# Strassen-type product chain: negations one step earlier in ScalarE's order, added terms ahead in GpSimd's order, the sums in DRAM spread over other outer products

## Chip, cores and metric

The kernel runs on one core of a Trainium2 chip. The metric is the device time of one execution in microseconds (us), the median over several runs. A profile of one execution shows where the time goes.

## What is computed

The reference is a sparse-autoencoder-like pair of matrix products in float32:

```python
f = relu(einsum('bld,ldf->bf', x, W_enc) + b_enc)      # x: 2048 x 2 x 1024, W_enc: 2 x 1024 x 4096
x_hat = einsum('bf,lfd->bld', f, W_dec) + b_dec        # W_dec: 2 x 4096 x 1024
```

With the two layers taken together both products have 2048 rows; the first contracts over 2048 and gives 4096 columns, the second contracts over 4096 and gives 2048 columns.

## The kernel before

**Four passes of seven outer products.** Each product is cut into two passes ("enc", 0), ("enc", 1), ("dec", 0), ("dec", 1), called enc0, enc1, dec0, dec1 here. A pass is a 2x2 block product by a Winograd form of Strassen's method: seven outer products in the order O1, O2, O6, O5, O4, O3, O7, whose left operand (A side, side 0) and right operand (W side, side 1) are quadrants or sums of quadrants (`OUTER`, `RECIPES`). Each outer product is again a 2x2 block product by the same method: seven products at positions 0 to 6, whose operands are blocks "11", "12", "21", "22" or sums of them (S1 to S4, T1 to T4) that VectorE makes in SBUF (`sum_a`, `sum_w`). So there are 28 outer products and 196 products, numbered by `step` (7 x outer product + position). A block is 128 x 2048 float32, 1 MB.

**One product.** Each operand is split into a high part in fp32r (ScalarE, `make_hi`, L545 for A and L548 for W) and a low part (VectorE, L603 and L611), in two chunks per product and a ring of three chunks. TensorE does 24 matmuls of 128x512 per chunk (L712 to L714: hi x hi, hi x lo, lo x hi). ScalarE makes chunk t once TensorE is done with chunk t - 3. Results in PSUM are added into two buffers in SBUF by VectorE (L680) or copied by ScalarE (L559).

**Loading an operand of the next outer product.** SyncE loads the eight blocks for outer product v = u + 1 while u runs (`load`, L378): A11, W11, W12 at position 0; A21, A12, W22 at position 3; A22, W21 at position 4, each group behind waits for VectorE's splits. Where the recipe of an operand has a second quadrant (say S2 = S1 - A11, T2 = R - B12), three things follow for each block:
- ScalarE negates the loaded block in place (`negate`, L576, `scale=-1.0`), at the step that `NEG_AT` gives, behind that step's `make_hi`, evacuation and `finish` work;
- GpSimd issues a DMA that adds the second quadrant onto the block (`add_term`, L445);
- some of these sums are wanted later again, and GpSimd writes them to DRAM (`keep`, L452). VectorE may not overwrite such a block before that store has landed (`wait_kept`).
The eight blocks of O6 in enc0, dec0 and dec1 all take the three steps (A side S2, W side T2); those of O6 in enc1 take them on the W side alone. O5, O4, O3 and O7 take the negation and the added term on one side or both. O1 and O2 take none.

**Sums in DRAM.** S1 = A21 + A22 on the A side and R = B11 + B22 on the W side are made in DRAM, once for each pass: SyncE copies the first quadrant (`copy_pre`, L393), GpSimd adds the second by DMA two steps later (`add_pre`, L479), block by block. The A side has them in enc0, dec0 and dec1, the W side in all four. First users are the added terms of O6 (`w_raw<-w_pre`, `a_raw<-f_sum` in the profile).

**Order.** Every engine's program is written out by hand in a loop over steps, and each waits on semaphores in that order. An engine that waits holds back all that is behind it. GpSimd's order in a step is: `add_pre`, `add_buffers`, the added terms and kept stores, `add_spilled`, `store_onto`. The positions of the eight blocks in ScalarE's and GpSimd's order before the change:

```python
NEG_AT = {(0, "11"): (-1, 2), (1, "11"): (-1, 2), (1, "12"): (-1, 2), (0, "21"): (-1, 4),
          (0, "12"): (-1, 5), (1, "22"): (-1, 5), (0, "22"): (-1, 6), (1, "21"): (-1, 6)}
PRE_STEP = [1] + [((p - 1) * len(OUTER) + O4) * POSITIONS for p in range(1, len(PASSES))]   # 1, 28, 77, 126
```

Of the kernel before, what the change touches and what calls it, by code (L numbers as in the profile page):

```python
# [11 lines left out]
COLS = KT * N  # L12
# [11 lines left out]
O1, O2, O6, O5, O4, O3, O7 = range(7)  # L24
# [103 lines left out]
def counts():  # L128

    first, terms_before, terms, kept, kept_before = {}, {}, {}, {}, {}  # L130
    for side, slots in ((0, A_SLOTS), (1, W_SLOTS)):
        loads, adds, keeps = [0] * slots, [0] * slots, [0] * slots
        for u in range(OUTERS):
# [12 lines left out]

FIRST, TERMS_BEFORE, TERMS, KEPT, KEPT_BEFORE = counts()

NEG_AT = {(0, "11"): (-1, 2), (1, "11"): (-1, 2), (1, "12"): (-1, 2), (0, "21"): (-1, 4),
          (0, "12"): (-1, 5), (1, "22"): (-1, 5), (0, "22"): (-1, 6), (1, "21"): (-1, 6)}  # L150
NEG_ORDER = sorted(((u + NEG_AT[side, b][0]) * POSITIONS + NEG_AT[side, b][1], list(NEG_AT).index((side, b)), u, side, b)
                   for u in range(OUTERS) for side, b in NEG_AT if recipe(u, side)[1][1])
NEG_COUNT = {(u, side, b): i + 1 for i, (_, _, u, side, b) in enumerate(NEG_ORDER)}
# [64 lines left out]
FINISH_ORDER = [job for step in sorted(OUTPUT_AT) for job in OUTPUT_AT[step] if job[1] == FINISH]  # L218
FINISHED = {(u, b, s): (i + 1) * NT for i, (u, how, b, c, s) in enumerate(FINISH_ORDER)}

PRE_PASSES = [[0, 2, 3], [0, 1, 2, 3]]
PRE_STEP = [1] + [((p - 1) * len(OUTER) + O4) * POSITIONS for p in range(1, len(PASSES))]
STEPS = PRODUCTS + 12


def build(nc, xT, w_enc, b_enc, w_dec, b_dec, out):
# [10 lines left out]
    with ExitStack() as ctx:  # L237
# [121 lines left out]
        def pre_terms(p, side, b):  # L359

            u = p * len(OUTER)
            if side == 1:
                return source(u, 1, "R", b), ["B11", "B22"]
            return source(u, 0, "S1", b), ["A21", "A22"]
# [3 lines left out]
        @block.sync  # L368
        def _(sp):
            def load(u, side, b):  # L370
                if u >= OUTERS:
                    return
                name, (term, _, _) = recipe(u, side)
                s = SLOT[side][u][b]
                wait_source(sp, u, side, term, b)
                if KEPT_BEFORE[side, u, b]:
                    sp.wait_ge(kept[side][s], KEPT_BEFORE[side, u, b])
                sp.dma_start(raw[side][:, s, :], source(u, side, term, b)).then_inc(loaded[side][s], 16)  # L378

            def store(u, how, b, c, s):  # L380
                if how == FINISH:
                    sp.wait_ge(finished, FINISHED[u, b, s])
                else:
                    wait_complete(sp, u, b, s)
                i, j = AT[s]
                to = spilled[u // len(OUTER), i, j, :, :] if how == SPILL else result(u, c, s)
                sp.dma_start(to, part(b, s)).then_inc(stored[b][s], 16)

            def copy_pre(p, side, b):
                if p in PRE_PASSES[side]:  # L390
                    to, terms = pre_terms(p, side, b)
                    wait_source(sp, p * len(OUTER), side, terms[0], b)
                    sp.dma_start(to, source(p * len(OUTER), side, terms[0], b)).then_inc(pre_copied[side][b], 16)  # L393

            for side, b in ((0, "11"), (1, "11"), (0, "12"), (1, "21"), (0, "21"), (1, "12"), (1, "22"), (0, "22")):
                load(0, side, b)
            for step in range(STEPS):
                u, pos = divmod(step, POSITIONS)
                v = u + 1
                if pos == 0:  # L400
                    if u >= 1 and v < OUTERS:
                        sp.wait_ge(a_split, chunks(u - 1, 6))
                        sp.wait_ge(w_split, chunks(u - 1, 6))
                    load(v, 0, "11")
                    load(v, 1, "11")
                    load(v, 1, "12")
                if pos == 3 and v < OUTERS:
                    sp.wait_ge(a_summed, SUMS_EACH * u + S4)
                    sp.wait_ge(a_split, chunks(u, 2))
                    load(v, 0, "21")  # L410
                    sp.wait_ge(a_split, chunks(u, 3))
                    load(v, 0, "12")
                    sp.wait_ge(w_split, chunks(u, 3))
                    load(v, 1, "22")
                if pos == 4 and v < OUTERS:
                    sp.wait_ge(a_split, chunks(u, 4))
                    load(v, 0, "22")
                    sp.wait_ge(w_split, chunks(u, 4))
                    load(v, 1, "21")
                for job in OUTPUT_AT.get(step - 1, []):  # L420
                    if job[1] != ONTO:
                        store(*job)
                for p in range(len(PASSES)):
                    if 0 <= step - PRE_STEP[p] < 4:
                        b = A_BLOCKS[step - PRE_STEP[p]]
                        copy_pre(p, 0, b)
                        copy_pre(p, 1, b)
            for b in range(2):
                for s in SUBS:
                    wait_stored(sp, b, s, STORED[OUTERS - 1, b, s])  # L430

        @block.gpsimd
        def _(pool):
# [13 lines left out]
            def keep(u, side, b):  # L447
                if u >= OUTERS or not is_kept(u, side):
                    return
                name = OUTER[u % len(OUTER)][side]  # L450
                wait_loaded(pool, side, u, b)
                pool.dma_start(source(u, side, name, b), slot(side, u, b)).then_inc(kept[side][SLOT[side][u][b]], 16)  # L452
# [19 lines left out]
                pool.dma_start(result(u, c, s), part(b, s), accum_op=ALU.add).then_inc(final_stored[b][s], 16)  # L472

            def add_pre(p, side, b):
                if p in PRE_PASSES[side]:
                    to, terms = pre_terms(p, side, b)
                    wait_source(pool, p * len(OUTER), side, terms[1], b)
                    pool.wait_ge(pre_copied[side][b], 16 * (PRE_PASSES[side].index(p) + 1))
                    pool.dma_start(to, source(p * len(OUTER), side, terms[1], b), accum_op=ALU.add, max_dma_last_dim=4 * COLS).then_inc(pre_added[side][b], 16)  # L479

            for step in range(STEPS):
                u, pos = divmod(step, POSITIONS)
                v = u + 1
                for p in range(len(PASSES)):
                    if 0 <= step - PRE_STEP[p] - 2 < 4:
                        b = A_BLOCKS[step - PRE_STEP[p] - 2]
                        add_pre(p, 0, b)
                        add_pre(p, 1, b)
                q = step - 1
                w, sub = q // POSITIONS, SUB_OF[q % POSITIONS]  # L490
                if 0 <= q < PRODUCTS and LAST_PART[sub] == q % POSITIONS and what(w)[0][0] == "enc" and w % len(OUTER) == O7:
                    add_buffers(w, sub)
                if pos == 2:
                    add_term(v, 0, "11")
                    add_term(v, 1, "11")
                    add_term(v, 1, "12")
                if pos == 4:
                    keep(v, 0, "11")
                    keep(v, 1, "11")
                    keep(v, 1, "12")  # L500
                    add_term(v, 0, "21")
                if pos == 5:
                    add_term(v, 0, "12")
                    add_term(v, 1, "22")
                if pos == 6:
                    keep(v, 0, "21")
                    add_term(v, 0, "22")
                    add_term(v, 1, "21")
                    keep(v, 0, "12")
                    keep(v, 1, "22")  # L510
                if pos == 0 and u > 0:
# [233 lines left out]
```

## Time and profile before

| | us |
|---|---|
| median of 3 runs | 2273.38 (2272.49 to 2273.53) |
| the profiled execution, its own time | 2272.44 |
| its span, first to last instruction | 2270.6 |
| TensorE busy | 2162.0 (95% of the span) |
| VectorE busy | 1775.5 (78%) |
| ScalarE busy | 1141.1 (50%) |
| TensorE's mean granted clock | 0.978 of full speed |

The profile of one execution has a page of totals, and views that are read from the same trace: windows (busy time of each engine, granted TensorE clock and busy share of the 16 DMA engines in a stretch), the chain that ended last (what released what, in order of time), the timeline of one engine, and DMA issues with their time to landing. Times in the views count from the start of the span.

### The profile page before, as it was taken

What the parts mean: (1) busy time and instruction counts of PE and PEld (TensorE: products, weight loads), DVE (VectorE), ACT (ScalarE), POOL (GpSimd) and SP (SyncE); (2) the same over time, 40 slices, a digit from 0 to 9 for tenths busy, and PEclk for the clock granted to TensorE, in tenths of its full rate; (3) what the DMA queues carried; (4) which work ended last, traced back from release to release, by engine and by line L of the source; (5) the groups of instructions that cost most, each with busy time, mean ns of one, the idle gap of its engine ahead of it and who ended that gap; (6) DMA issues with size and microseconds to landing.
All of it is one profiled execution on the core that took longest, in us unless ns stands there. A gap on an engine that the chain in (4) does not pass through costs nothing.

```text
span 2270.6 us, 23155 instructions
## 1 busy us (share of the span) xinstructions
PE 2162.0 (95%) x9408; PEld 1781.2 (78%) x9408; DVE 1775.5 (78%) x1336; ACT 1141.1 (50%) x1125; POOL 172.1 (8%) x216
## 2 busy tenths in 40 slices
PE   8997999999999999999999799986999989999997
PEld 6885888777888888888888688865888867888885
DVE  7767889767878998898679589856777859888983
ACT  4463444555755544356656445643544444444542
POOL 0010001110000000000001000010000010001110
PEclk9998999999999999999999899998999999999998
DMA  9999488997938757986876975998976399588986
GB/s 351 299 313 295 130 238 249 307 312 243 290 142 283 233 168 250 273 286 207 254 268 197 322 201 171 292 281 233 303 204 185 111 314 284 153 231 219 231 189 121
DMA packets 72138, 546.80 MB, mean 241 GB/s; under 512 B 8608, under 2 KB 8608, under 8 KB 8608
## 3 DMA queue, kind: packets, MB, share of 16 engines
q0 software_dynamic: 30528, 222.31, 44.6%
q1 hardware_dynamic: 41216, 322.98, 36.1%
q8 instruction: 75, 1.23, 0.2%
q14 instruction: 31, 0.25, 0.0%
q10 hardware_dynamic: 288, 0.02, 0.0%
HBM read 406.87 MB, written 188.74 MB: 262 GB/s over the span
## 4 chain that ended last, share of the span: by engine, by line
PE 69%; DMA 17%; issue 6%; DVE 5%; ACT 1%; POOL 1%; SPq 0%; POOLq 0%; DVEq 0%; ACTq 0%
PE ps L712 23%; PE ps L713 23%; PE ps L714 23%; DMA w_raw<-w_pre 4%; DMA a_raw<-f_sum 4%; DMA a_raw<-xT 2%; DMA x_sum<-a_raw 2%; DMA a_raw<-f_raw 2%; DMA w_raw<-w_enc 2%; DVE w_lo L611 1%; DVE a_lo L603 1%; DMA a_raw<-x_sum 1%; DMA f_sum<-a_raw 1%; DVE quarter L680 1%; DVE a_raw L632 0%
## 5 line engine op out<-in xcount | busy, mean ns | idle before, releaser
L712 PE MATMUL ps<-a_hi,w_hi 128*128 128x512 f32 x3136 | 1232.4, 393 | 92.2 <-DVE w_lo L611 48.8
L713 PE MATMUL ps<-a_lo,w_hi 128*128 128x512 f32 x3136 | 1229.2, 392 | 0.0
L714 PE MATMUL ps<-a_hi,w_lo 128*128 128x512 f32 x3136 | 1228.4, 392 | 0.0
L545 ACT ACTIVATE a_hi<-a_raw 128x1024 fp32r<-128x1024 f32 x392 | 414.9, 1058 | 775.2 <-PE ps L714 721.0
L712 PEld LDWEIGHTS ps<-a_hi,w_hi 128*128 128x128 f32 x3136 | 594.6, 190 | 224.0 <-issue 100.4
L603 DVE TENSOR_TENSOR a_lo<-a_raw,a_hi 128x1024 fp32r<-128x1024 f32 x392 | 478.2, 1220 | 325.9 <-ACT a_hi L545 325.9
L714 PEld LDWEIGHTS ps<-a_hi,w_lo 128*128 128x128 f32 x3136 | 594.2, 189 | 125.1
L713 PEld LDWEIGHTS ps<-a_lo,w_hi 128*128 128x128 f32 x3136 | 594.6, 190 | 123.4
L548 ACT ACTIVATE w_hi<-w_raw 128x1024 fp32r<-128x1024 f32 x392 | 410.6, 1047 | 226.8 <-DMA w_raw<-w_pre 72.4
L611 DVE TENSOR_TENSOR w_lo<-w_raw,w_hi 128x1024 fp32r<-128x1024 f32 x392 | 477.8, 1219 | 30.8 <-ACT w_hi L548 30.8
L680 DVE TENSOR_TENSOR quarter<-ps,quarter 128x1024 f32<-128x1024 f32 x328 | 390.4, 1218 | 46.1 <-PE ps L714 46.1
L576 ACT ACTIVATE w_raw<-w_raw 128x2048 f32<-128x2048 f32 x64 | 120.2, 1900 | 5.9 <-DMA w_raw<-w_enc 3.3
L620 DVE TENSOR_TENSOR a_raw<-a_raw 128x2048 f32<-128x2048 f32 x28 | 64.0, 2286 | 62.1 <-DMA f_sum<-a_raw 29.9
L559 ACT ACTIVATE quarter<-ps 128x1024 f32<-128x1024 f32 x64 | 65.5, 1027 | 81.0 <-PE ps L714 81.0
L570 ACT ACTIVATE quarter<-quarter,b_enc_cols 128x512 f32<-128x512 f32 x128 | 81.4, 710 | 1.1 <-DVE quarter L680 1.1
L576 ACT ACTIVATE a_raw<-a_raw 128x2048 f32<-128x2048 f32 x36 | 68.4, 1901 | 22.4 <-DMA a_raw<-f_sum 22.4
L627 DVE TENSOR_TENSOR a_raw<-a_raw 128x2048 f32<-128x2048 f32 x28 | 64.0, 2285 | 3.2 <-issue 2.8
L655 DVE TENSOR_TENSOR w_raw<-w_raw 128x2048 f32<-128x2048 f32 x28 | 64.2, 2292 | 1.0
L648 DVE TENSOR_TENSOR w_raw<-w_raw 128x2048 f32<-128x2048 f32 x28 | 64.0, 2285 | 0.0
L634 DVE TENSOR_TENSOR a_raw<-a_raw 128x2048 f32<-128x2048 f32 x28 | 64.0, 2285 | 0.0
L653 DVE TENSOR_TENSOR w_raw<-w_raw 128x2048 f32<-128x2048 f32 x28 | 64.0, 2285 | 0.0
L632 DVE TENSOR_TENSOR a_raw<-a_raw 128x2048 f32<-128x2048 f32 x28 | 64.0, 2285 | 0.0
(24 smaller groups left out, 272.5 us busy)
## 6 DMA issues: line engine op xcount, KB each, us to landing
w_raw<-w_enc SPq DMA_DIRECT2D x48, 1024.0 KB, 15.5
w_raw<-w_dec SPq DMA_DIRECT2D x48, 1024.0 KB, 14.2
a_raw<-f_raw SPq DMA_DIRECT2D x40, 1024.0 KB, 8.8
a_raw<-xT SPq DMA_DIRECT2D x32, 1024.0 KB, 11.8
f_raw<-quarter SPq DMA_DIRECT2D x32, 1024.0 KB, 12.3
x_hat<-quarter POOLq DMA_DIRECT2D x32, 1024.0 KB, 15.0
a_raw<-x_sum SPq DMA_DIRECT2D x24, 1024.0 KB, 11.5
w_raw<-w_enc POOLq DMA_DIRECT2D x24, 1024.0 KB, 13.4
```

The lines of the kernel that those rows point to most:

```text
L545: act.activation(a_hi[:, r, :], slot(0, u, A_OF[pos])[:, cols], ACT.Copy).then_inc(a_hi_made, 1)
L548: act.activation(w_hi[:, r, :], slot(1, u, W_OF[pos])[:, cols], ACT.Copy).then_inc(w_hi_made, 1)
L559: act.activation(part(to, s)[:, cols], ps[q % 2 * PAIRS + n][:, :], ACT.Copy).then_inc(act_evacs, 1)
L570: act.activation(tile, tile, ACT.Relu, bias=b_enc_cols[:, at:at + 1]).then_inc(finished, 1)
L576: act.activation(slot(side, u, b), slot(side, u, b), ACT.Copy, scale=-1.0).then_inc(negated, 1)
L603: dve.tensor_tensor(a_lo[:, r, :], slot(0, u, A_OF[pos])[:, cols], a_hi[:, r, :].bitcast(f32), ALU.subtract).then_inc(a_split, 1)
L611: dve.tensor_tensor(w_lo[:, r, :], slot(1, u, W_OF[pos])[:, cols], w_hi[:, r, :].bitcast(f32), ALU.subtract).then_inc(w_split, 1)
L655: dve.tensor_tensor(b11, b22, b11, ALU.subtract).then_inc(w_summed, 1)
L680: dve.tensor_tensor(part(to, s)[:, cols], ps[q % 2 * PAIRS + n][:, :], part(before, s)[:, cols], ALU.add).then_inc(dve_evacs, 1)
L712: pe.matmul(bank, w_hi[:, r, w], a_hi[:, r, x], start=start, stop=False, skip_group_check=True)
L713: pe.matmul(bank, w_hi[:, r, w], a_lo[:, r, x], start=False, stop=False, skip_group_check=True)
L714: last = pe.matmul(bank, w_lo[:, r, w], a_hi[:, r, x], start=False, stop=stop, skip_group_check=True)
```

## The change

Three edits. (1) Each entry of `NEG_AT` goes one position down, so ScalarE negates a block one product (one step) earlier in its order. (2) In GpSimd's order the added terms go one position down with them; so do the kept stores of A11, W11, W12 and A21, while those of A12 and W22 stay at position 6 and now stand a step behind the added terms of A22 and W21, as those of A22 and W21 stay at position 0 of the next outer product. (3) The sums in DRAM start elsewhere, in steps: W side of pass 1 at 50 to 53 (before 28 to 31); A side of pass 2 at 63, 66, 69, 72 and W side at 64, 67, 70, 73 (before both at 77 to 80); W side of pass 3 at 77, 80, 83, 86 and A side at 112, 115, 118, 121 (before both at 126 to 129). Those of pass 0 stay. The second quadrant is still added two steps behind its copy.

```diff
--- before.py
+++ after.py
@@ -146,8 +146,8 @@
 
 FIRST, TERMS_BEFORE, TERMS, KEPT, KEPT_BEFORE = counts()
 
-NEG_AT = {(0, "11"): (-1, 2), (1, "11"): (-1, 2), (1, "12"): (-1, 2), (0, "21"): (-1, 4),
-          (0, "12"): (-1, 5), (1, "22"): (-1, 5), (0, "22"): (-1, 6), (1, "21"): (-1, 6)}
+NEG_AT = {(0, "11"): (-1, 1), (1, "11"): (-1, 1), (1, "12"): (-1, 1), (0, "21"): (-1, 3),
+          (0, "12"): (-1, 4), (1, "22"): (-1, 4), (0, "22"): (-1, 5), (1, "21"): (-1, 5)}
 NEG_ORDER = sorted(((u + NEG_AT[side, b][0]) * POSITIONS + NEG_AT[side, b][1], list(NEG_AT).index((side, b)), u, side, b)
                    for u in range(OUTERS) for side, b in NEG_AT if recipe(u, side)[1][1])
 NEG_COUNT = {(u, side, b): i + 1 for i, (_, _, u, side, b) in enumerate(NEG_ORDER)}
@@ -218,8 +218,13 @@
 FINISH_ORDER = [job for step in sorted(OUTPUT_AT) for job in OUTPUT_AT[step] if job[1] == FINISH]
 FINISHED = {(u, b, s): (i + 1) * NT for i, (u, how, b, c, s) in enumerate(FINISH_ORDER)}
 
+PRE_STEPS = {(0, 0): (1, 1), (1, 0): (1, 1), (1, 1): (7 * POSITIONS + 1, 1), (0, 2): (9 * POSITIONS, 3),
+             (1, 2): (9 * POSITIONS + 1, 3), (1, 3): (11 * POSITIONS, 3), (0, 3): (16 * POSITIONS, 3)}
 PRE_PASSES = [[0, 2, 3], [0, 1, 2, 3]]
-PRE_STEP = [1] + [((p - 1) * len(OUTER) + O4) * POSITIONS for p in range(1, len(PASSES))]
+PRE_AT = {}
+for (side, p), (first, apart) in PRE_STEPS.items():
+    for i, b in enumerate(A_BLOCKS):
+        PRE_AT.setdefault(first + i * apart, []).append((p, side, b))
 STEPS = PRODUCTS + 12
 
 
@@ -387,10 +392,9 @@
                 sp.dma_start(to, part(b, s)).then_inc(stored[b][s], 16)
 
             def copy_pre(p, side, b):
-                if p in PRE_PASSES[side]:
-                    to, terms = pre_terms(p, side, b)
-                    wait_source(sp, p * len(OUTER), side, terms[0], b)
-                    sp.dma_start(to, source(p * len(OUTER), side, terms[0], b)).then_inc(pre_copied[side][b], 16)
+                to, terms = pre_terms(p, side, b)
+                wait_source(sp, p * len(OUTER), side, terms[0], b)
+                sp.dma_start(to, source(p * len(OUTER), side, terms[0], b)).then_inc(pre_copied[side][b], 16)
 
             for side, b in ((0, "11"), (1, "11"), (0, "12"), (1, "21"), (0, "21"), (1, "12"), (1, "22"), (0, "22")):
                 load(0, side, b)
@@ -420,11 +424,8 @@
                 for job in OUTPUT_AT.get(step - 1, []):
                     if job[1] != ONTO:
                         store(*job)
-                for p in range(len(PASSES)):
-                    if 0 <= step - PRE_STEP[p] < 4:
-                        b = A_BLOCKS[step - PRE_STEP[p]]
-                        copy_pre(p, 0, b)
-                        copy_pre(p, 1, b)
+                for p, side, b in PRE_AT.get(step, []):
+                    copy_pre(p, side, b)
             for b in range(2):
                 for s in SUBS:
                     wait_stored(sp, b, s, STORED[OUTERS - 1, b, s])
@@ -472,40 +473,38 @@
                 pool.dma_start(result(u, c, s), part(b, s), accum_op=ALU.add).then_inc(final_stored[b][s], 16)
 
             def add_pre(p, side, b):
-                if p in PRE_PASSES[side]:
-                    to, terms = pre_terms(p, side, b)
-                    wait_source(pool, p * len(OUTER), side, terms[1], b)
-                    pool.wait_ge(pre_copied[side][b], 16 * (PRE_PASSES[side].index(p) + 1))
-                    pool.dma_start(to, source(p * len(OUTER), side, terms[1], b), accum_op=ALU.add, max_dma_last_dim=4 * COLS).then_inc(pre_added[side][b], 16)
+                to, terms = pre_terms(p, side, b)
+                more = source(p * len(OUTER), side, terms[1], b)
+                wait_source(pool, p * len(OUTER), side, terms[1], b)
+                pool.wait_ge(pre_copied[side][b], 16 * (PRE_PASSES[side].index(p) + 1))
+                pool.dma_start(to, more, accum_op=ALU.add, max_dma_last_dim=4 * COLS).then_inc(pre_added[side][b], 16)
 
             for step in range(STEPS):
                 u, pos = divmod(step, POSITIONS)
                 v = u + 1
-                for p in range(len(PASSES)):
-                    if 0 <= step - PRE_STEP[p] - 2 < 4:
-                        b = A_BLOCKS[step - PRE_STEP[p] - 2]
-                        add_pre(p, 0, b)
-                        add_pre(p, 1, b)
+                for p, side, b in PRE_AT.get(step - 2, []):
+                    add_pre(p, side, b)
                 q = step - 1
                 w, sub = q // POSITIONS, SUB_OF[q % POSITIONS]
                 if 0 <= q < PRODUCTS and LAST_PART[sub] == q % POSITIONS and what(w)[0][0] == "enc" and w % len(OUTER) == O7:
                     add_buffers(w, sub)
-                if pos == 2:
+                if pos == 1:
                     add_term(v, 0, "11")
                     add_term(v, 1, "11")
                     add_term(v, 1, "12")
-                if pos == 4:
+                if pos == 3:
                     keep(v, 0, "11")
                     keep(v, 1, "11")
                     keep(v, 1, "12")
                     add_term(v, 0, "21")
-                if pos == 5:
+                if pos == 4:
                     add_term(v, 0, "12")
                     add_term(v, 1, "22")
-                if pos == 6:
+                if pos == 5:
                     keep(v, 0, "21")
                     add_term(v, 0, "22")
                     add_term(v, 1, "21")
+                if pos == 6:
                     keep(v, 0, "12")
                     keep(v, 1, "22")
                 if pos == 0 and u > 0:
```

## Rows read from the trace of the kernel before

**Rows 1.** The page: busy tenths of the DMA engines in 40 slices.

```profile
DMA  9999488997938757986876975998976399588986
```

**Rows 2.** Windows, one per outer product: stretch, length, engines busy, PEclk, DMA share, GB/s.

```profile
658.55:734.71 76.16, 76.16 (x337) 63.06 (x336) 63.71 (x49) 43.65 (x45) 5.19 (x7) 1.00 0.64 201
165.79:261.88 96.09, 81.48 (x337) 66.41 (x336) 68.89 (x52) 37.81 (x36) 5.09 (x7) 0.91 0.82 257
414.20:494.82 80.62, 77.26 (x337) 62.75 (x336) 66.01 (x50) 49.69 (x48) 9.18 (x12) 1.00 0.98 312
494.82:582.39 87.57, 79.40 (x337) 64.84 (x336) 62.45 (x46) 42.33 (x47) 4.02 (x5) 0.94 0.82 255
1267.83:1364.01 96.18, 82.13 (x337) 66.86 (x336) 68.89 (x52) 37.92 (x36) 5.09 (x7) 0.91 0.82 257
1440.17:1523.19 83.02, 76.32 (x337) 62.90 (x336) 61.84 (x49) 42.48 (x44) 10.06 (x12) 0.98 1.02 304
1523.19:1626.82 103.63, 83.87 (x337) 67.65 (x337) 70.07 (x53) 47.36 (x45) 6.83 (x8) 0.88 0.93 261
...
1856.99:1949.36 92.37, 79.40 (x338) 64.38 (x336) 68.90 (x52) 35.26 (x32) 8.33 (x11) 0.93 0.95 272
...
2101.68:2177.84 76.16, 76.16 (x338) 63.06 (x336) 65.91 (x51) 42.58 (x36) 10.52 (x12) 1.00 0.95 234
```

**Rows 3.** The chain that ended last, dec0 O4 into O3: start, length, what.

```profile
1482.24 35.58 DMA a_raw<-f_sum
...
1520.28 37.66 DMA a_raw<-f_raw
```

**Rows 4.** DMA issues in 1420 to 1545: queue, count, median us to landing.

```profile
w_pre<-w_dec POOLq DMA_DIRECT2D x4, 1024.0 KB, 38.6
...
w_raw<-w_dec POOLq DMA_DIRECT2D x1, 1024.0 KB, 13.6
```

**Rows 5.** The chain that ended last, dec0 O2 into O6.

```profile
1236.93 21.80 DMA a_raw<-f_sum
...
1259.45 19.07 DMA f_sum<-a_raw
```

**Rows 6.** Windows in dec0 O2, columns as in rows 2.

```profile
1200.00:1210.00 10.00, 10.00 (x45) 8.28 (x45) 10.00 (x8) 3.94 (x4) 0.00 (x0) 1.00 0.01 2
...
1220.00:1230.00 10.00, 10.00 (x46) 8.28 (x45) 9.96 (x8) 5.71 (x9) 1.11 (x2) 1.00 1.02 283
```

**Rows 7.** Timelines of ScalarE and TensorE at a late negation, with idle time before.

```profile
1517.85 1.91 ACT L576 ACTIVATE a_raw<-a_raw 128x2048 f32<-128x2048 f32 x1 [13.17 <-DMA a_raw<-f_sum]
...
1523.19 0.77 PE L712 MATMUL ps<-a_hi,w_hi 128*128 128x512 f32 x1 [6.70 <-issue]
```

**Rows 8.** The chain that ended last, enc0 O2: the load of W12.

```profile
77.92 37.10 DMA w_raw<-w_enc
```

**Rows 9.** ScalarE's timeline at steps 8 and 187: last `make_hi`; a negation that waits.

```profile
96.24 1.04 ACT L548 ACTIVATE w_hi<-w_raw 128x1024 fp32r<-128x1024 f32 x1
...
2151.80 1.04 ACT L548 ACTIVATE w_hi<-w_raw 128x1024 fp32r<-128x1024 f32 x1
...
2168.17 1.92 ACT L576 ACTIVATE w_raw<-w_raw 128x2048 f32<-128x2048 f32 x1 [2.64 <-DMA w_raw<-w_dec]
```

**Rows 10.** Load issues in dec1 O2 and enc0 O3, and ScalarE's last `make_hi` there.

```profile
L378 SPq DMA_DIRECT2D w_raw<-w_dec x1: 332/332/332, 1812.4 to 1812.4; - x1
...
DMA to landing us min/median/max: 20.4/20.4/20.4
...
1820.08 1.05 ACT L548 ACTIVATE w_hi<-w_raw 128x1024 fp32r<-128x1024 f32 x1
...
L378 SPq DMA_DIRECT2D w_raw<-w_enc x1: 328/328/328, 463.8 to 463.8; - x1
...
DMA to landing us min/median/max: 18.8/18.8/18.8
...
468.79 1.04 ACT L548 ACTIVATE w_hi<-w_raw 128x1024 fp32r<-128x1024 f32 x1
```

## The prediction

> **What bounds the kernel now.** I read the windows first, one for each of the 28 outer products. Twenty-one take the same 76.16 us to within 0.1, as enc1 O6 does, the first row, or lie within 2.7 of it; TensorE is busy in all of such a window at the full clock [rows 2]. So the kernel is bound by TensorE, and a change can only touch seven windows that are much longer. Their excess over 76.16, in the order of the rows: enc0 O6 19.9, enc0 O3 4.5, enc0 O7 11.4, dec0 O6 20.0, dec0 O4 6.9, dec0 O3 27.5, dec1 O6 16.2; together 106.4 [rows 2]. Part of each is the clock: it stands at 0.88 to 0.94 in the long ones, since TensorE comes back from a stop at the lower of its two levels for some microseconds. I keep that share inside the excess.
>
> Then the chain that ended last, at each of these places. At dec0 O4 into O3 it runs through a load of 35.58 us and an added term of 37.66 us [rows 3]. Among the DMA issues of that stretch the second quadrants of the sums in DRAM take 38.6 us to land, while an added term ahead of it took 13.6 [rows 4]: eight copies and eight adds of 1 MB are put out in six steps there. At dec0 O6 the chain is added term, then kept store, of block A21: 21.80 and 19.07 us [rows 5], behind which VectorE's S3 and so TensorE wait. Last the DMA share by stretch: 0.01 before the added terms of dec0 O6 start, 1.02 twenty microseconds later [rows 6]. In enc0 the DMA engines are full from the start [rows 1].
>
> **The sum.** It starts from the profiled execution's own time, 2272.44 us. No instruction is added or removed: the negations and all DMAs are as many as before. One step is 76.16 / 7 = 10.9 us.
>
> *Sums of pass 3 leave dec0 O4 and O3* (excess 34.3). The W side goes to enc1 O4 and O3, the A side to dec0 O6 and O5, one block per three steps. What remains at the old place is like dec1 O3, which has the same recipe, a DMA share of 0.95, and no excess [rows 2]. I take 0.8 left, -33.5; bounds: none left, or 8 (as much as enc0 O3 with four sums beside it, and some more for the stores of x_hat).
>
> *Sums of pass 1 leave enc0 O4 and O3* (W side alone). The DMA share in enc0 O3 is 0.98 [rows 2], and four copies and four adds go out of that full stretch, which runs on into O7. Excess of O3 and O7 together 15.9; the stop in O7 is an added term that lands late. Negations one step earlier help here only by what a load leaves. I leave 3.7, -12.2; bounds 0 and 15.9 left.
>
> *Negations and added terms one step up, dec0 O6 and dec1 O6* (20.0 and 16.2). Here the DMA engines are idle just before the first three added terms [rows 6], their loads landed long ago, and these terms and their kept stores start 10.9 earlier. The later blocks gain less, because their loads are put out when they were. A21's added term stood behind the kept store of W12 and not only behind its own negation, so it gains some 6.5. S3 and W21 follow it. Bounds of each gain: 0, and one step, 10.9. I take -7 in dec0, where the first copy of the A side of pass 3 goes out at step 112 into this full stretch and costs an estimated microsecond or two, and -8 in dec1.
>
> *What ScalarE's wait costs.* A negation that waits for its load holds back the next `make_hi`. How late may a block be? ScalarE's last `make_hi` of a step starts one and a half products, 16.3 us, before TensorE needs the first of the next step. Of that go 2.1 for this `make_hi` (two of 1.04 [rows 9]), 1.9 for the last negation and 3.4 from its end, 1519.76, to TensorE's start, 1523.19 [rows 7]: 8.9 us are left. The same rows bear it out: a wait of 13.17 stopped TensorE for 6.70, with `finish` work ahead of it that the other places lack [rows 7]. Now lay the new positions over the landings of before. W12 of enc0 O6 landed at 115.0 [rows 8], ScalarE is free at 97.3 [rows 9]: 17.7 late, 8.8 more than it may be. W21 of dec1 O7 landed at 2168.2, ScalarE is free at 2152.8 [rows 9]: 15.3 late, 6.4 over. W22 of dec1 O6: 1832.8 against 1821.1, 11.7 late, 2.8 over. W21 of enc0 O7: 482.6 against 469.8, 12.8 late, 3.9 over [rows 10]. The last two lie just ahead of a stop that waits for DMA anyway and are inside the terms above. In enc0 O6 the DMA engines are full all through [rows 1], so its 19.9 isn't shortened; the new stop of 8.8 is mostly time that would be waited later, but it also holds back VectorE's splits and with them the next loads. I take +3; bounds 0 and +14 (8.8, and some 5 for a clock at the lower level and later loads). For W21 of dec1 O7 nothing later takes it back. Its load may be faster, since the first three added terms will be out of its way; +3, bounds 0 and +9.
>
> *New homes of the sums.* Pass 2 now lies in enc1 O6 and O5, beside negations, two transfers in three steps. Pass 1 lies beside the stores of f_raw in enc1 O1. The DMA share in enc1 O6 is 0.64 [rows 2]. I take +1; bounds 0 and 10.
>
> *GpSimd's order.* The added terms now pass the accumulating stores to x_hat of a step and the kept stores wait ahead of them; these stores start up to a step later. Nothing is charged: their buffer is written again an outer product later, and without that cover it would be 10.9 once.
>
> Sum: -33.5 - 12.2 - 7 - 8 + 3 + 3 + 1 = -53.7, so 2218.7, and I say 2218. The median of the runs lies 0.9 above the profiled execution, which this ignores.
>
> **The rivals.**
>
> *R1, the loads get slower.* An added term that starts earlier shares the DMA engines with the loads that ScalarE waits for next. For it: that load of 37.10 us in a full stretch [rows 8] against 20.4 [rows 10]. Against it: the work that goes early in dec0 and dec1 O6 goes into idle engines. Then the two O6 gain nothing, enc0 O6 costs 8.8, dec1 O7 6.4, and enc0 O3 and O7 keep 3.9 more: 2218.7 + 15 + 5.8 + 3.4 + 3.9 = 2246.8.
> The Trainium skill ("DMA: Bandwidth & Descriptors", "Issuing engines are not separate DMA queues") says that DMAs from the sync and gpsimd queues run on the same 16 engines and interleave. By that rule the sum is R1's, by the idle share ahead of the added terms it is the forecast's; the trace shows full engines with both kinds in flight.
>
> *R2, the sums cost as much at their new place.* Pass 2 meets negations where before it met none. At the most that is the 34.3 of pass 3 again: 2253. Against it: one block in three steps instead of one in each, and a share of 0.64.
>
> *R3, slower: there is no 8.9 us of room.* If VectorE, whose queue is also behind ScalarE, has no slack at positions 1 to 4, the whole lateness comes onto TensorE: 17.7 + 15.3 + 11.7 + 12.8 = 57.5, and the O6 gain nothing: 2272.4 - 33.5 - 12.2 + 57.5 = 2284. It turns slower when the room is below (57.5 - 45.7) / 4 = 3.0 us. Against it is the pair of rows with 13.17 and 6.70.
>
> *R4, the stop in dec0 O3 isn't the sums'* but that of the x_hat stores beside them; then the first two terms fall away: 2264. Against it: dec1 O3, which stores as much.
>
> **How the numbers follow.** Forecast 0.60, R1 0.22, R2 0.08, R3 0.04, R4 0.04; 0.02 that several cancel to no change. A difference under 0.2% can't be told from none here. All but R3 and the last are faster: 0.94, 0.02, 0.04. The forecast's own bounds, taken together half-way, give 2202 to 2236; to hold 8 in 10 the range must take in R1 and starts a little lower: 2200 to 2248.
>
> **What would show it.** In the profile after: dec0 O4, O3 and O7 at about 76 each; enc0 O3 at 76 to 77, O7 near 80; dec0 O6 near 89 and dec1 O6 near 84; a new stop of 5 to 10 us in enc0 O2 at step 9, with ScalarE waiting for `w_raw<-w_enc`, and a smaller one in dec1 O3 at step 188. Wrong would be: added terms of 30 us and more in enc1 O6 to O4 (R2), dec0 and dec1 O6 still at 96 and 92 (R1), stops of over 12 us at negations (R3), or a long dec0 O3 with no sums in its stretch (R4).

## The result and the profile after

The changed kernel takes 2195.5 us (median of 4 runs, 2194.4 to 2196.3) against 2272.9 before: ratio 0.9659, 95% interval 0.9642 to 0.9676. It is 77 us faster; 54 were forecast, and 2195.5 lies 4.5 below the stated range. Its profiled execution has a span of 2193.1, 77.5 less than before.

The windows of the outer products say where the time came from. The columns are: stretch, length, busy time of PE, PEld, DVE, ACT and POOL, granted clock, DMA share, GB/s. The rows are enc0 O2, O6, O3, O7; enc1 O2; dec0 O2, O6, O4, O3; dec1 O2, O6, O3.

```profile
89.77:179.18 89.41, 78.85 (x338) 64.49 (x337) 63.53 (x49) 50.56 (x49) 12.46 (x17) 0.94 1.02 296
179.18:255.34 76.16, 76.16 (x338) 63.06 (x337) 65.88 (x51) 38.05 (x36) 4.03 (x5) 1.00 0.87 293
407.65:484.70 77.05, 76.45 (x337) 62.99 (x336) 65.70 (x51) 49.72 (x48) 9.16 (x12) 1.00 0.97 276
484.70:560.86 76.16, 76.16 (x337) 63.06 (x336) 59.27 (x45) 42.60 (x47) 3.47 (x4) 1.00 0.82 270
637.02:715.96 78.94, 76.69 (x337) 62.91 (x336) 63.72 (x49) 43.51 (x45) 6.60 (x9) 1.00 0.86 270
1172.92:1250.17 77.25, 76.44 (x337) 62.98 (x336) 63.61 (x49) 50.79 (x49) 10.82 (x15) 1.00 0.87 252
1250.17:1327.77 77.60, 76.45 (x338) 62.98 (x336) 65.71 (x51) 37.70 (x36) 6.55 (x8) 1.00 1.02 337
1403.93:1480.09 76.16, 76.16 (x338) 63.06 (x336) 65.79 (x51) 45.29 (x48) 3.50 (x4) 1.00 0.74 219
1480.09:1556.25 76.16, 76.16 (x338) 63.06 (x336) 65.88 (x51) 44.69 (x40) 6.93 (x8) 1.00 0.89 244
...
1708.57:1786.43 77.86, 76.44 (x337) 62.98 (x336) 63.52 (x49) 43.39 (x37) 12.26 (x17) 1.00 0.87 245
1786.43:1867.58 81.15, 78.15 (x338) 64.08 (x336) 65.79 (x51) 35.01 (x32) 6.20 (x8) 0.98 0.94 283
2019.90:2100.25 80.35, 78.00 (x337) 64.14 (x336) 65.89 (x51) 42.11 (x36) 10.57 (x12) 0.98 0.94 232
```

Against the lengths of before [rows 2]: dec0 O4 and O3 are undisturbed, and so are enc0 O6 and O7. Dec0 O6 has 1.4 over 76.16 left of 20.0, dec1 O6 5.0 of 16.2, enc0 O3 0.9 of 4.5. New stops stand in enc0 O2 (13.3 over), dec1 O3 (4.2), enc1 O2 (2.8), dec1 O2 (1.7) and dec0 O2 (1.1).

The stop in enc0 O2 is the one that was foreseen. ScalarE's timeline at step 8 shows two negations that wait for their loads, the second until 115.19:

```profile
107.57 1.92 ACT L575 ACTIVATE w_raw<-w_raw 128x2048 f32<-128x2048 f32 x1 [5.56 <-DMA w_raw<-w_enc]
115.19 1.91 ACT L575 ACTIVATE w_raw<-w_raw 128x2048 f32<-128x2048 f32 x1 [5.71 <-DMA w_raw<-w_enc]
```

and TensorE's timeline has the stop behind it, 8.85 where 8.8 was worked out. From the end of that negation, 117.10, to TensorE's start it is 3.4 again, as in [rows 7].

```profile
120.54 0.76 PE L711 MATMUL ps<-a_hi,w_hi 128*128 128x512 f32 x1 [8.85 <-issue]
```

The other 4.4 of that window's 13.3 are a second stop of 1.7 at step 13 and 2.7 of slower matmuls (78.85 busy at a granted clock of 0.94, where an undisturbed window has 76.16).

In dec0 O2 the DMA engines were idle until the first three added terms went out. The terms start at 1183 now, 67 us ahead of O6's first matmul, where it was 55 before. These are the windows around that start, to be read beside [rows 6]:

```profile
1172.00:1182.00 10.00, 10.00 (x46) 8.27 (x45) 8.15 (x7) 6.36 (x6) 0.00 (x0) 1.00 0.00 0
1182.00:1192.00 10.00, 10.00 (x46) 8.29 (x45) 10.00 (x8) 7.89 (x7) 3.11 (x4) 1.00 0.77 148
```

### The profile page after: what moved, and what is told of

Read it like the earlier page. It is cut to its first block, busy times and chain, and to the rows that moved or that the text cites. A ratio compares the mean times of both kernels' runs of the same rounds, so it can differ in the third digit from the quotient of the medians.

```text
span 2193.1 us, 23155 instructions
## 1 busy us (share of the span) xinstructions
PE 2143.7 (98%) x9408; PEld 1770.4 (81%) x9408; DVE 1774.2 (81%) x1336; ACT 1140.4 (52%) x1125; POOL 173.0 (8%) x216
## 4 chain that ended last, share of the span: by engine, by line
PE 79%; DMA 8%; issue 6%; DVE 5%; ACT 1%; POOL 0%; SPq 0%; POOLq 0%; DVEq 0%; ACTq 0%
PE ps L711 26%; PE ps L713 26%; PE ps L712 26%; DMA w_raw<-w_enc 4%; DMA w_raw<-w_dec 2%; DVE w_lo L610 1%; DVE a_lo L602 1%; DMA a_raw<-f_raw 1%; DMA w_raw<-w_pre 1%; DVE quarter L679 1%; DVE a_raw L633 1%; ACT a_hi L544 0%; DVE a_raw L631 0%; POOL x_hat L473 0%; DVE w_raw L647 0%
## 5 line engine op out<-in xcount | busy, mean ns | idle before, releaser
L711 PE MATMUL ps<-a_hi,w_hi 128*128 128x512 f32 x3136 | 1224.5, 390 | 32.9 <-issue 21.1
## 6 DMA issues: line engine op xcount, KB each, us to landing
w_raw<-w_dec SPq DMA_DIRECT2D x48, 1024.0 KB, 12.9
f_raw<-quarter SPq DMA_DIRECT2D x32, 1024.0 KB, 13.9
```

What stands on the lines that cost most here:

```text
L711: pe.matmul(bank, w_hi[:, r, w], a_hi[:, r, x], start=start, stop=False, skip_group_check=True)
```

## Experiments

Each kernel was timed beside the kernel before; ratios are to that. "Excess" is the length of an outer product's window less 76.16.

### One half of the change alone

`negs_only`: edits 1 and 2, sums in DRAM at their old steps.

```diff
-PRE_STEPS = {(0, 0): (1, 1), (1, 0): (1, 1), (1, 1): (7 * POSITIONS + 1, 1), (0, 2): (9 * POSITIONS, 3), ...
+PRE_STEPS = {(0, 0): (1, 1), (1, 0): (1, 1), (1, 1): (28, 1), (0, 2): (77, 1), (1, 2): (77, 1), (0, 3): (126, 1), (1, 3): (126, 1)}
```

> Edits 1 and 2 alone; the sums in DRAM start at their old steps. The parts add up (theory A): O6 of enc0, dec0 and dec1 gain what they gained in the changed kernel (with the outer product ahead of each: 6.7, 17.5 and 9.6 us, 33.8 together), dec0 O4 and O3 keep their 34: 2239 us, 2232 to 2246. The parts meet (theory B): negations one step up wait longer for the loads that the old sums slow down (35.58 us for one of them), so dec0 O3 grows by 5 to 15: 2245 to 2255.

Measured: 2227.8 us, ratio 0.980 (0.9784 to 0.9816), 44 less than before. Enc0 O3 and O7, dec0 O6, dec0 O4 and O3:

```profile
407.05:488.30 81.25, 78.31 (x338) 64.05 (x336) 68.10 (x52) 49.70 (x48) 9.72 (x13) 0.98 1.02 314
488.30:564.46 76.16, 76.16 (x338) 63.08 (x336) 59.27 (x45) 42.60 (x47) 3.45 (x4) 1.00 0.81 266
1251.02:1327.18 76.16, 76.16 (x338) 63.08 (x336) 65.98 (x51) 37.94 (x36) 4.01 (x5) 1.00 0.88 297
1403.34:1489.40 86.06, 78.44 (x338) 64.47 (x336) 65.80 (x51) 44.83 (x48) 10.28 (x12) 0.96 1.01 305
1489.40:1588.36 98.96, 80.01 (x338) 65.05 (x336) 65.88 (x51) 44.88 (x40) 6.93 (x8) 0.90 0.97 267
```

The old sums still cost 32.7 in dec0 O4 and O3. But O7 of enc0 is whole without any sum moved, and so is dec0 O6. Both expectations missed: 2227.8 lies below 2232, since the 11.4 of enc0 O7 were not counted among what the negations give.

`sums_only`: edit 3 alone.

```diff
-NEG_AT = {(0, "11"): (-1, 1), (1, "11"): (-1, 1), (1, "12"): (-1, 1), (0, "21"): (-1, 3),
-          (0, "12"): (-1, 4), (1, "22"): (-1, 4), (0, "22"): (-1, 5), (1, "21"): (-1, 5)}
+NEG_AT = {(0, "11"): (-1, 2), (1, "11"): (-1, 2), (1, "12"): (-1, 2), (0, "21"): (-1, 4),
+          (0, "12"): (-1, 5), (1, "22"): (-1, 5), (0, "22"): (-1, 6), (1, "21"): (-1, 6)}
 (added terms in GpSimd's order at 2, 4, 5, 6)
```

> Edit 3 alone; negations, added terms and kept stores as before. Theory A: dec0 O4, O3 and O7 give back 36, enc0 O3 and O7 10 to 15, the three O6 keep 19.9, 20.0 and 16.2, dec0 O6 perhaps 1 or 2 more for the copy at step 112: 2222 to 2228. Theory B: the sums were harmful only as long as the negations stood late, which would leave dec0 O3 above 90: 2235 or more.

Measured: 2241.5 us, ratio 0.9861 (0.9846 to 0.9876), 30 less. That is 13.5 above theory A's range; the time is one of theory B, but its sign, a dec0 O3 above 90, isn't there. Enc0 O7, enc1 O5, dec0 O6, dec0 O3:

```profile
490.31:577.22 86.91, 78.08 (x337) 63.93 (x336) 62.36 (x46) 42.24 (x47) 4.01 (x5) 0.96 0.82 256
805.70:889.89 84.19, 79.00 (x338) 64.86 (x336) 65.88 (x51) 35.36 (x32) 6.00 (x7) 0.96 0.96 266
1270.69:1368.37 97.68, 80.12 (x338) 65.41 (x336) 68.89 (x52) 37.80 (x36) 7.72 (x10) 0.91 0.99 305
1520.69:1596.85 76.16, 76.16 (x338) 63.06 (x336) 65.84 (x51) 44.92 (x40) 6.93 (x8) 1.00 0.86 247
```

Dec0 O3 is whole: that gain belongs to the sums. Enc0 O7 keeps 10.8 of 11.4: that one doesn't. Enc1 O5 has 8.0 that it had not before, from the sums of pass 2 beside negations; with the negations a step earlier the changed kernel hasn't got it. These two are what theory A left out. The two halves give 44 and 30, together 75 of the 77. They are not independent, though: the 8.0 in enc1 O5 go away with the early negations, and the 2.8 in enc1 O2 stand in neither half alone.

### Which of the early blocks counts

Three kernels have the sums at the new steps and only some of the blocks one step early (the edits are shortened to a table of positions). `first_late`: A11, W11, W12 as before the change, the rest early. `first_early`: those three early, the rest as before. `tail_late`: all early but A22 and W21.

```diff
 # blocks:     A11 W11 W12 | A21 | A12 W22 | A22 W21   (positions of negation and added term)
-# changed:         1      |  3  |    4    |    5
+# first_late:      2      |  3  |    4    |    5
+# first_early:     1      |  4  |    5    |    6
+# tail_late:       1      |  3  |    4    |    6
```

> The changed kernel, but the last two blocks (A22, W21) are negated and added at position 6, as before the change. Passing theory: the gain in O6 comes from these two added terms going out ahead of the next outer product's three loads and of a store or two; behind them again, W21's term takes 28 us and more to land, dec0 O6 has an excess of 9 to 15 instead of 1.4, dec1 O6 10 to 14, enc0 O6 5 or more: 2213 to 2225. Idle theory: the gain comes from the engines that stood idle ahead of the first three terms, which are still early; W21's term lands at most 8 later than in the changed kernel, dec0 O6 stays below 5: 2197 to 2205.

> The changed kernel, but the first three blocks (A11, W11, W12) are negated and added at position 2, as before the change; A21 stays at 3, A12 and W22 at 4, A22 and W21 at 5. Early-start theory: the O6 gain because the first three terms fill engines that stand idle, and the whole queue behind them moves up. Without that dec0 O6 goes back to an excess of 8 to 14 and dec1 O6 to 8 to 12; the stop of 9 us in enc0 O2 goes away. About 2200 to 2212. Order theory: what counts is that the last terms go out ahead of the next outer product's loads; then dec0 and dec1 O6 stay below 6 and 7, and the time is 2188 to 2198.

> The changed kernel, but only the first three blocks are one step early; the other five are negated and added at positions 4, 5 and 6, as before the change. Early-start theory: dec0 and dec1 O6 keep most of the gain, with excesses of 3 to 8 (21.4 and 16.1 without any early negation); 2200 to 2212. Order theory: they go back to 12 and more each: 2218 or more.

Measured: `tail_late` 2201.2 us, 0.9687 (0.9672 to 0.9701). `first_late` 2239.5, 0.9857 (0.9841 to 0.9874). `first_early` 2213.7, 0.9745 (0.973 to 0.9759). `tail_late` is where the idle theory put it. `first_late` is 27 above the range of the early-start theory and 41 above the other's, and its dec0 and dec1 O6 (17.8 and 16.2) lie above the 8 to 14 and 8 to 12 of the early-start theory; `first_early` has the excesses expected (7.2 and 5.9) and a time 1.7 above the range. Dec0 O6 and dec1 O6 in `first_late`, no better than in `sums_only` by more than 4:

```profile
1257.81:1351.74 93.93, 81.41 (x337) 66.38 (x336) 68.97 (x52) 37.77 (x36) 7.67 (x10) 0.93 1.02 316
1816.07:1908.48 92.41, 80.11 (x338) 64.80 (x337) 68.80 (x52) 35.00 (x32) 8.36 (x11) 0.93 0.96 284
```

in `first_early`:

```profile
1267.51:1350.91 83.40, 79.04 (x338) 64.94 (x336) 67.03 (x52) 37.61 (x36) 7.09 (x9) 0.96 1.02 324
1808.39:1890.45 82.06, 78.08 (x337) 64.10 (x336) 67.68 (x52) 35.25 (x32) 6.35 (x8) 0.98 0.94 271
```

and in `tail_late`:

```profile
1260.30:1341.08 80.78, 78.08 (x338) 64.07 (x337) 65.79 (x51) 37.47 (x36) 7.17 (x9) 0.98 1.02 327
1799.65:1881.28 81.63, 78.11 (x337) 63.99 (x336) 66.76 (x52) 35.04 (x32) 6.38 (x8) 0.98 0.93 271
```

So the three first blocks carry most of it, 28 of the 46 us between `sums_only` and the changed kernel, and without them the other five carry 2. `first_late` is 44 slower than the changed kernel, though five blocks are early in it, and one stop is gone (enc0 O2 has 0.6 left of 13.3); beside the three O6, stops of 6 to 7 us stand in enc0, dec0 and dec1 O3.

Dec0 O6 had two stops before the change. The first, half a step in, waited for the kept store of A21 [rows 5]. That store lands 11.0 after O6's first matmul in `sums_only`, 7.2 after it in `first_late`, and 2.0 ahead of it in `first_early`, where this stop is gone. The second, one step in, waited for the last added term, that of W21. DMA issues with us to landing, at that one instruction, for the kernel before, `sums_only`, `first_late`, `first_early`, `tail_late` and the changed kernel:

```profile
w_raw<-w_pre POOLq DMA_DIRECT2D x1, 1024.0 KB, 32.9
```
```profile
w_raw<-w_pre POOLq DMA_DIRECT2D x1, 1024.0 KB, 34.8
```
```profile
w_raw<-w_pre POOLq DMA_DIRECT2D x1, 1024.0 KB, 32.8
```
```profile
w_raw<-w_pre POOLq DMA_DIRECT2D x1, 1024.0 KB, 20.4
```
```profile
w_raw<-w_pre POOLq DMA_DIRECT2D x1, 1024.0 KB, 18.8
```
```profile
w_raw<-w_pre POOLq DMA_DIRECT2D x1, 1024.0 KB, 17.5
```

In `sums_only` and `first_early` it goes out at the same place, 7.1 and 7.5 ahead of O6's first matmul, and yet lands at +27.7 in one and at +12.9 in the other. The instruction didn't move; what stood ahead of it did. The first three terms went out into the idle engines, and the last one landed 14 us faster. TensorE needs the term by about +8.4 (one step, less 2.5, which lie between the landing and the end of the stop in the kernel before); in the changed kernel it goes out at -13.9 and lands at +3.6.

Between issue and landing of this term the DMA engines moved these amounts, first in `sums_only`, then in `first_early` (q0 is GpSimd's queue):

```profile
DMA packets 1417, 11.17 MB, mean 321 GB/s; under 512 B 167, under 2 KB 167, under 8 KB 167
q0 software_dynamic: 707, 5.14, 59.9%
...
DMA packets 896, 6.55 MB, mean 321 GB/s; under 512 B 97, under 2 KB 97, under 8 KB 97
q0 software_dynamic: 425, 3.08, 60.9%
```

The rate is the same, the amount isn't: the longer time is time in a queue.

### Taking the next loads out of the queue

`loads_later`: edit 3 alone, and in the O6 the loads of A11, W11 and W12 of the next outer product go out at position 1. No negation moves.

```diff
-                if pos == 0:
+                if pos == (1 if u % len(OUTER) == O6 else 0):
                     if u >= 1 and v < OUTERS:
-                        sp.wait_ge(a_split, chunks(u - 1, 6))
-                        sp.wait_ge(w_split, chunks(u - 1, 6))
+                        sp.wait_ge(a_split, chunks(u, 0) if u % len(OUTER) == O6 else chunks(u - 1, 6))
+                        sp.wait_ge(w_split, chunks(u, 0) if u % len(OUTER) == O6 else chunks(u - 1, 6))
```

> Edit 3 alone, and in the four O6 the loads of A11, W11 and W12 of the next outer product go out one step later (position 1 instead of 0, behind the splits of position 0). Nothing is negated or added earlier. Passing theory: the three loads are no longer ahead of the last added terms, so W21's term lands 8 to 12 sooner, dec0 O6 has an excess of 8 to 13 instead of 20, dec1 O6 6 to 10 instead of 16, enc0 O6 8 to 14 instead of 20; 25 to 30 below the run of edit 3 alone. Idle theory: at most 3 each, since no idle time is filled; within 8 of edit 3 alone.

Measured: 2217.8 us, 0.9757 (0.9741 to 0.9774), 23.7 below `sums_only`, a little less than the 25 to 30 of the passing theory. Enc0, dec0 and dec1 O6:

```profile
165.53:253.37 87.84, 80.37 (x337) 65.49 (x336) 68.90 (x52) 37.70 (x36) 5.21 (x8) 0.94 0.88 282
1262.23:1350.99 88.76, 80.05 (x337) 64.77 (x336) 68.89 (x52) 37.70 (x36) 7.75 (x10) 0.96 1.00 317
1809.25:1895.44 86.19, 79.93 (x338) 65.14 (x336) 68.90 (x52) 35.35 (x32) 7.80 (x10) 0.96 1.00 299
```

Their excesses are 11.7, 12.6 and 10.0, where `sums_only` has 20.0, 21.5 and 16.3. In dec0, W21's term takes 26.6 to land instead of 34.8:

```profile
w_raw<-w_pre POOLq DMA_DIRECT2D x1, 1024.0 KB, 26.6
```

Three megabytes less ahead of it are worth 8 us. This is the passing theory in its own right, and the three excesses are as it said; but in `tail_late`, where it said dec0 O6 would go back to 9 and more, 4.6 came. Passing the loads pays as long as the queue is long; the idle stretch filled beforehand shortens it so far that little is left to pass.

What stands behind both is what is still in flight when the last term goes out, but not the mere number of transfers. These are the transfers issued before W21's term of dec0 O6 and not yet landed when it goes out, counted by the queue that issued them:

| | GpSimd's | SyncE's | us to landing |
|---|---|---|---|
| `sums_only` | 4 | 5 | 34.8 |
| `first_late` | 4 | 3 | 32.8 |
| `loads_later` | 4 | 2 | 26.6 |
| `first_early` | 3 | 5 | 20.4 |
| `tail_late` | 2 | 5 | 18.8 |
| the changed kernel | 3 | 1 | 17.5 |

`first_early` has eight ahead and needs 20.4, `loads_later` six and needs 26.6. The last of the five transfers of SyncE's in `first_early` landed 28.0 after the term went out, later than the term itself, while all that GpSimd had issued before it landed first. So a term waits out what is left in GpSimd's own queue, and SyncE's transfers slow it by their share. With SyncE's at 5, GpSimd's 4, 3 and 2 go with 34.8, 20.4 and 18.8; with GpSimd's at 4, SyncE's 5, 3 and 2 go with 34.8, 32.8 and 26.6. Some of the transfers counted are nearly done, and what is issued later slows the term too, so no price per transfer can be read from the table.

### GpSimd's order, and the spread at the old place

`act_only`: the changed kernel with GpSimd's order as before the change.

```diff
-                if pos == 1:
+                if pos == 2:
                     add_term(v, 0, "11")
 (and 3, 4, 5 back to 4, 5, 6; keeps at 4 and 6)
```

> The changed kernel with GpSimd's order as before the change (added terms at positions 2, 4, 5 and 6, kept stores at 4 and 6); negations early. If only the negations hold GpSimd back, nothing changes: within 3 us of the changed kernel's 2195.5. If GpSimd's place behind the sums in DRAM and the accumulating stores matters, the terms of dec1 (behind stores to x_hat) start up to 10.9 later and dec1 O6 goes from 4.9 to 8 or more, with 5 to 15 us in all: 2200 to 2210.

Measured: 2197.2 us, 0.9668 (0.9653 to 0.9682), which can't be told from the changed kernel. GpSimd's queue waits for the negations, and where its instructions stand among the steps is all one.

`spread_in_place`: the kernel before, sums of pass 3 one block per three steps at the old place (written in the form that the changed kernel has for its steps).

```diff
-             (0, 3): (126, 1), (1, 3): (126, 1)
+             (0, 3): (126, 3), (1, 3): (127, 3)
```

> The kernel before, but the sums of pass 3 are spread at their old place: A side at steps 126, 129, 132, 135, W side at 127, 130, 133, 136 (before both at 126 to 129). If the stop in dec0 O4 and O3 comes from eight copies and eight adds put out at once, spreading them over three times the steps takes 15 to 25 of the 36 us away: 2247 to 2257. If it comes from the traffic as such beside the negations of O3 and O7, the stops are only handed on: within 8 of the kernel before, 2264 to 2275.

Measured: 2269.5 us (10 runs), 0.9987 (0.9978 to 0.9996), as expected where the stops are handed on. Dec0 O3 and O7:

```profile
1515.61:1596.42 80.81, 77.15 (x337) 62.69 (x336) 62.02 (x49) 44.56 (x40) 9.51 (x11) 1.00 1.02 300
1596.42:1701.74 105.32, 78.65 (x336) 64.63 (x337) 63.56 (x47) 35.44 (x36) 5.23 (x6) 0.87 0.77 219
```

The stop is handed on: O4's excess of 6.9 goes and O3's falls from 27.5 to 4.7, but O7's rises from 1.7 to 29.2. Spreading takes 2 of the 36 us away; at this place it doesn't help. Whether the sums at their new place need the spreading wasn't tried.

### Better versions

`best_old4`: the changed kernel with the old positions for enc1 O6, dec0 O5, dec1 O5 and dec1 O7. `best_w12`: that, and W12 of enc0 O6 back at position 2. `best_loads`: that, and the loads for the outer product after O6 one step later in enc0, dec0 and dec1, enc0 O5 at old positions too (the edits are shortened).

```diff
+OLD_PLACES = (9, 17, 24, 27)        # best_loads: (3, 9, 17, 24, 27), and loads at position 1 in u = 2, 16, 23
+
+def places(u):
+    if u in OLD_PLACES:
+        return 2, 2, 4, 5, 6         # A11 W11 | W12 | A21 | A12 W22 | A22 W21
+    return 1, 1, 3, 4, 5             # best_w12, best_loads: 1, 2, 3, 4, 5 for u = 2
```

> The changed kernel, but the operands of four outer products (enc1 O6, dec0 O5, dec1 O5, dec1 O7) have their negations and added terms at the old positions; there the early negation only makes ScalarE wait for its load. Room theory: the stops of the changed kernel in enc1 O2 (2.7), dec0 O6 (1.3), dec1 O6 (4.9) and dec1 O3 (4.1) are these waits and go away, and their added terms still land in time as they did before the change: 13 less, 2182, 2179 to 2186. Backlog theory: going back moves the queue down again and stops come back at the next outer products: less than 5 gained, 2190 or more.

> The kernel of the run before in this list, and W12 of enc0 O6 is negated at position 2 again while A11 and W11 stay at 1. Its load lands at 115, so its added term can't go out sooner than before in either place; only ScalarE no longer waits for it at step 8. Room theory: the stop of 9 us in enc0 O2 shrinks to 1 or 2 (W11 lands at 107.5), and since TensorE then reaches O6 sooner, 3 to 7 come back there as a wait for W21's term: 3 to 9 less in all, 2173 to 2180. Rival: the stop of 9 us was what kept the next loads out of the way, so all of it comes back in O6: within 3.

> The kernel of the run before in this list, and in enc0, dec0 and dec1 O6 the three loads of the next outer product go out one step later (their negations, enc0 O5 among them, at the old positions). In the kernel with the sums moved alone this took 8 to 9 us from each O6; here the queue is short enough in dec0 and dec1, so only enc0 O6 can gain: 0 to 5 less. Rival: the three loads land too late for negations at position 2 in O5, and 2 to 6 are lost.

Measured: `best_old4` 2187.4 us, 0.9622 (0.9604 to 0.9639). `best_w12` 2186.0, 0.9623 (0.9597 to 0.9649). `best_loads` 2182.2, 0.9599 (0.958 to 0.9619), the lowest of all, 13 below the changed kernel; its interval overlaps with those of the other two. The first missed its range by 1.4; for the second it was the rival's "within 3" that came. In `best_old4` dec1 O6 and dec1 O3 are free of stops:

```profile
1785.15:1861.56 76.41, 76.41 (x337) 62.99 (x336) 65.89 (x51) 35.38 (x32) 6.34 (x8) 1.00 0.98 290
2013.88:2090.04 76.16, 76.16 (x337) 63.06 (x336) 65.91 (x51) 42.58 (x36) 10.53 (x12) 1.00 0.87 220
```

and so are enc1 O2 and dec0 O6 (0.0 each): those stops came from the early place of these four outer products' negations and added terms. 8 of the 13 us expected came in the times. In `best_w12` enc0 O2 and O6 trade the stop, as the rival said:

```profile
90.25:169.59 79.34, 76.99 (x338) 62.78 (x336) 60.71 (x47) 50.51 (x49) 12.03 (x16) 1.00 1.02 306
169.59:257.66 88.07, 78.63 (x337) 64.29 (x336) 68.90 (x52) 37.59 (x36) 4.57 (x6) 0.96 0.87 278
```

3.2 and 11.9 instead of 13.5 and 0.0: no gain. TensorE comes sooner to a term that lands when the full engines have got to it: W21's term takes 30.7 to land there. Its profiled execution (2196.1) was the slowest of four and has 5.9 more in dec0 O3 besides; `act_only` has 6.0 in the same place and `best_old4` nothing, and why isn't shown. `best_loads` moves the stop of enc0 once more, to 9.1 in O2 and 3.1 in O6: 3 less than in `best_w12`, as expected.

## Why the prediction missed

**The failed step** is the size of the gain from earlier negations in O6: "The later blocks gain less ... Bounds of each gain: 0, and one step, 10.9. I take -7 ... and -8", and for enc0 "its 19.9 isn't shortened". Dec0 O2 and O6 together gave 17.5, dec1 O2 and O6 9.5, enc0 O2 and O6 6.7 where +3 was put down. Two of these lie outside the stated bounds. I moved each block's added term by what its own load and negation allow, and kept its time to landing. But the time to landing holds the wait in the queue, and that fell from 32.9 to 17.5 at W21's term. A21's term, which was to gain 6.5, lands 18.4 sooner against O6's first matmul. `first_early` shows it alone: W21's term at the same place in the order, 34.8 against 20.4. The bound of one step was wrong too: W21's term lands 14.8 sooner there. With every term at its favourable bound the sum comes to 2200.4, so no choice within the bounds would have reached 2195.5. The first three terms themselves land faster alone than beside the loads of position 3 (W12's in 15.2 instead of 19.6 us); whether that is all of the difference over one step wasn't tried.

In enc0 the reason that was given fails too. "The DMA engines are full all through", it said, and before the change they were [rows 1]. Yet O6's 19.9 went to 0 and O2 took 13.3 in its place. W21's term took 16.4 to land there, not 33.1: TensorE stood still at step 9 while the DMA engines worked on, and the next loads went out behind that term (last section). In `best_w12`, without that stop, 11.9 come back in O6. That the stop is what emptied the queue is inferred from these two runs.

The range was also worked out wrongly. The bounds lie 18.3 below and 60.4 above the forecast in all; half of each gives 2210 to 2249, not 2202 to 2236.

**Term by term.** The sums of pass 3: -33.5 said, -34.3 measured, and `sums_only` shows that they are the cause. Enc0 O3 and O7: -12.2 said, -15.0 measured, but for a wrong reason in O7: moving the sums takes 0.7 from its stop, moving the negations all of it. The same error as above, since its stop too ended with a last added term in a long queue (24.8 to landing before, 18.0 after). The stop at step 9: 8.8 said, 8.85 measured. That the size fits to 0.1 is partly luck, since W12's load doesn't always land at the same time: `act_only` has 12.0 there and `best_old4` 10.1. But the room of 8.9 holds in all three: the negation began 17.8, 20.9 and 19.0 after ScalarE was free, and less the stop that is 8.9 each time. Dec1 O3: +3 said, +4.2 measured, its W21 as named, with a stop of 2.4 at step 188 where 6.4 were worked out. New homes of the sums: +1 said, +2.8 measured, but not where I looked. SyncE puts out four copies of pass 1 among the stores of f_raw, and then the loads for enc1 O6. The chain that ended last has one of these loads,

```profile
625.54 29.26 DMA w_raw<-w_enc
```

and ScalarE's early negation waits for it. In `best_old4`, with that negation late again, the stop is gone. GpSimd's order: nothing charged, nothing found. Dec0 O7 gave 1.7 more, which the sum had left out. All of it: 77.7 by windows, 77.5 by spans.

**The rivals.** R1 held that early added terms slow the loads that ScalarE waits for next. On the whole they didn't: of the five loads in dec0 O2 that follow the early terms four land faster (A21's in 9.4 instead of 12.8 us, W22's in 12.8 instead of 18.6) and one a little slower (W21's in 18.0 instead of 17.1), and the median of all 224 loads falls from 12.0 to 10.3 us:

```profile
DMA to landing us min/median/max: 4.7/12.0/50.5
DMA to landing us min/median/max: 4.7/10.3/37.1
```

Part of the work that was brought forward was no longer there when those loads came. The rule of the Trainium skill ("DMA: Bandwidth & Descriptors", "Issuing engines are not separate DMA queues") that both queues share the same 16 engines agrees with the traces: with three loads of SyncE's held back, GpSimd's term landed in 26.6 instead of 34.8 us. R1 drew only one consequence from it. Engines that are shared are also set free sooner. R2's stop does exist, 8.0 in enc1 O5 in `sums_only`, and the early negations cover it. R3 and R4 fell, by the 8.85 and by `sums_only`.

## What to carry over

- When transfers queue, price a late transfer by what is still in flight ahead of it, above all in its own queue, and ask for each edit which idle stretch of the DMA engines it fills. Starting the first transfers of a burst earlier brings the last ones forward too, here by more than the step they moved.
- An early wait on an in-order engine costs the lateness less the room, and the room can be worked out from the rows (8.9 us here). So advance first the operands whose loads have landed. But look at what the stop holds back before you take it away: in enc0 it came back as another.
- Spreading a burst beside a stretch that is full already only moves the stop. Put it where the next consumers have slack.

## Unexpected in the hardware's behaviour

An accumulating DMA of 1 MB from DRAM into SBUF took 7.8 us when alone (A11's of dec0 O6 in `first_early`), where a plain load took 4.7 (A11's in dec0 O2 before). Behind others W21's accumulating DMA of dec0 O6 took up to 34.8. At step 9 of enc0 TensorE stood still for 9 us and the next outer product was free of stops. SyncE's next three loads went out at 170 instead of 153, behind W21's term and no longer ahead of it, and the term landed at 181.6 instead of 191.6.
